# Own-block mirroring extended from six to all eight block rows of a graph attention kernel

**Profiler page.** The page is one execution under the profiler, slowest core; times in us unless marked ns, Lnnn a source line. Parts: engine busy times, 40 slices in busy tenths (PEclk is TensorE's granted clock), DMA queues, the critical chain, the costliest instruction groups (busy, mean ns, idle before and its releaser), DMA issues.

```text
span 857.6 us, 15070 instructions
## 1 busy us (share of the span) xinstructions
PE 830.8 (97%) x5830; PEld 577.0 (67%) x5830; DVE 616.6 (72%) x1721; ACT 338.8 (40%) x427; POOL 30.5 (4%) x44
## 2 busy tenths in 40 slices
PE   6889999999999999999999999999999999999995
PEld 5766666666677767777777788885555555555585
DVE  3889976796797788689788796997455555555565
ACT  4899787766665565554544122221000000000000
POOL 1110000000000000000000000000000000000000
PEclk9999999999999999999999999999999999999999
DMA  8855999898989999999999998860211111111000
GB/s 307 269 188 172 281 301 317 262 317 244 283 254 312 244 263 241 285 259 265 252 252 228 229 188 169 168 130 10 50 41 25 32 44 25 31 44 25 26 26 26
DMA packets 198471, 151.87 MB, mean 177 GB/s; under 512 B 159872, under 2 KB 175872, under 8 KB 190208
## 3 DMA queue, kind: packets, MB, share of 16 engines
q1 hardware_dynamic: 198128, 150.65, 65.8%
q10 hardware_dynamic: 272, 0.26, 0.1%
HBM read 76.94 MB, written 35.91 MB: 132 GB/s over the span
## 4 chain that ended last, share of the span: by engine, by line
issue 89%; DVE 4%; PE 3%; ACT 2%; POOL 1%; DMA 1%; POOLq 0%; DVEq 0%; ACTq 0%
PE ps L510 1%; DVE mask L966 1%; PE ps L499 1%; DVE values L1043 1%; DVE mask L961 1%; PE ps L524 1%; ACT similar L774 1%; ACT square_junk L765 1%; DMA Ph<-in_L_gnn_W_dram 1%; ACT edges L784 0%; DVE exps_split L1073 0%; DVE Ph L1101 0%; POOL rstd L472 0%; DVE Pl L1101 0%; DVE mask L995 0%
## 5 line engine op out<-in xcount | busy, mean ns | idle before, releaser
L625 PE MATMUL ps<-values,Ph 128*128 128x257 f16 x1024 | 279.0, 272 | 1.7 <-ACT sums L849 1.7
L627 PE MATMUL ps<-values,Ph 128*128 128x256 f16 x1024 | 280.0, 273 | 0.0
L629 PE MATMUL ps<-values,Pl 128*128 128x257 f16 x1024 | 278.3, 272 | 0.0
L672 PE MATMUL ps<-mask,values 128*128 128x512 f16 x896 | 195.7, 379 | 0.4 <-DVE mask L995 0.4
L582 PE MATMUL ps<-similar 128*128 128x512 f16 (+2 forms) x864 | 188.0, 366 | 2.7 <-DVE exps_split L1073 2.7
L995 DVE TENSOR_SCALAR mask<-words 128x512 uint16<-128x512 uint16 (+1 forms) x544 | 127.6, 278 | 50.5 <-PE ps L672 46.3
L672 PEld LDWEIGHTS ps<-mask,values 128*128 128x128 f16 x896 | 87.6, 98 | 103.6 <-DVE mask L995 0.9
L822 ACT ACTIVATE ps<-ps,exp_bias 128x1024 f32<-128x1024 f32 (+5 forms) x80 | 76.1, 951 | 161.1 <-PE ps L582 161.1
L582 PEld LDWEIGHTS ps<-similar 128*128 128x128 f16 x864 | 82.7, 98 | 80.7 <-DVE exps_split L1073 3.8
L784 ACT ACTIVATE edges<-adj_in,minus_half 128x2048 uint8<-128x2048 int32 x64 | 128.6, 2010 | 16.8 <-DMA adj_in<-in_adj_dram 16.8
L1073 DVE TENSOR_TENSOR exps_split<-ps,exps_split 128x1024 f16<-128x1024 f32 (+5 forms) x80 | 84.3, 1054 | 62.4 <-ACT exps_split L833 61.9
(11 more groups left out here) (113 smaller groups left out, 566.7 us busy)
## 6 DMA issues: line engine op xcount, KB each, us to landing
adj_in<-in_adj_dram SPq DMA_DIRECT2D x64, 1024.0 KB, 6.6
kept_exps<-exps_split SPq DMA_DIRECT2D x112, 256.0 KB, 3.8
X<-in_x_dram SPq DMA_DIRECT2D x8, 512.0 KB, 5.0
out_dram<-similar SPq DMA_DIRECT2D x7, 512.0 KB, 2.9
mirror_in<-kept_exps SPq DMA_TRANSPOSE x130, 4.2
exps_split<-in_x_dram SPq DMA_DIRECT2D x4, 512.0 KB, 4.2
mirror_in<-in_x_dram SPq DMA_DIRECT2D x4, 512.0 KB, 4.9
kept_exps<-exps_split SPq DMA_DIRECT2D x6, 192.0 KB, 2.8
```

Of the source, the lines that this page charges most:

```text
L625: nc.tensor.matmul(out_ps[:, t, 0:D + 1], hi, row[:, 0:D + 1], start=first and kk == 0, stop=False, skip_group_check=True)
L627: nc.tensor.matmul(out_ps[:, t, 0:D], hi, row[:, LOW:LOW + D], start=False, stop=False, skip_group_check=True)
L629: last = nc.tensor.matmul(out_ps[:, t, 0:D + 1], lo, row[:, 0:D + 1], start=False, stop=end and kk == 1, skip_group_check=True)
L672: last = nc.tensor.matmul(ps[:, k, :], x1s[:, ds(jb, 1), at:at + P].rearrange("p o n -> p (o n)"), mask16[:, b, :], start=first and b == 0 ...
```

**Starting point.**

| what | value |
|---|---|
| time, median of 3 runs | 860.45 us (859.35 to 862.93) |
| the profiled execution's own time | 859.25 us |
| its span in the profile | 857.6 us |
| TensorE matmul (PE) busy | 830.8 us (97%), 5830 matmuls |
| VectorE (DVE) busy | 616.6 us (72%) |
| ScalarE (ACT) busy | 338.8 us (40%) |
| granted TensorE clock | 0.998 |
| hardware DMA queue 1 | 65.8% of 16 engines' span |
| score matmuls, L582 | 864, busy 188.0 us |
| loads of `mirror_in` by transposing DMA | 130, 4.2 us to landing |

**Reference program.**

```python
def _L0_gnn_ref(h, adj, W):              # h = x (4096 x 256), adj 4096 x 4096
    Wh = h @ W.T
    norms = jnp.linalg.norm(Wh, axis=1, keepdims=True)
    sim = Wh @ Wh.T / (norms * norms.T + EPS)          # symmetric
    mask = (adj > 0) | jnp.eye(N, dtype=bool)          # not symmetric
    alpha = jax.nn.softmax(jnp.where(mask, sim, -jnp.inf), axis=1)
    return alpha @ Wh
...
x = _layernorm(x + _L0_gnn_ref(x, adj, L0_gnn_W), axis=-1)
x = _layernorm(x + _L1_gnn_ref(x, adj, ...), axis=-1)   # mean over neighbours, two linear layers, relu
return x
```

**Change tried.** One constant is raised, so that the block rows 6 and 7 treat their own diagonal block as rows 0 to 5 do.

```diff
-OWN_ROWS = 6
+OWN_ROWS = 8
```

**Effect.** New time over old: 1.0042, so close to no change.

| what | before | after |
|---|---|---|
| time, median of 20 runs | 859.96 us (858.07 to 864.83) | 863.67 us (860.0 to 869.93) |
| ratio after to before | | 1.0042, 95% interval 1.0024 to 1.0060 |
| the profiled execution's own time / its span | 859.25 / 857.6 us | 866.88 / 865.1 us |
| VectorE busy | 616.6 us | 617.0 us |
| loads of `mirror_in` / all packets | 130 / 198,471 | 136 / 202,600 |

The change costs 3.6 us (0.42% of 860). The profiled execution of the changed kernel is one of its long ones, 3.2 us over its median, so its trace shows the loss larger than the median has it.

The account below looks back on a forecast made before the run. The prediction took TensorE to bound rows 6 and 7: 3.8 us saved by shorter score matmuls, less 0.3 us given back at VectorE, makes 3.5 us, so 860.45 - 3.5 = 857.0 us, between 854.8 and 860.3.

Parts of the forecast that it names:

- TensorE bounds the rows, so columns come off the end: Rows 6 and 7: TensorE is always busy, so shorter score matmuls save 1.9 us a row, 3.8 us in all.
- tight place: Row 7, chunk 2: first masked unit needed at 562.3, ready at 561.5; slack 0.8 us, 0.3 us taken off the gain.
- the operands still arrive in time: Rows 6 and 7: condition for the 3.8 us saving, that TensorE's inputs come when needed despite six added stores and loads.
- VectorE comes out even: Rows 6 and 7: two more products in each of six units, offset by shorter lower halves and products; counted as even.
- The gain of row 6 "isn't lost": Row 6's gain of 1.9 us survives row 7's chunk 2, since VectorE runs off TensorE's buffers and moves forward with it.
- The way to the other side: DMA queues: six late loads each stop TensorE 1.5 us, 9 us lost against 3.8, 865.6 us; slower by over 0.5%: 0.09.

**Why the prediction was wrong.**

**The main cause.** The change made the kernel 0.42% slower (0.24 to 0.60%) mainly because the added stores and transposed loads of block row 6 went into SyncE's queue, which was already full for most of that row: its DMAs held it for 43.9 of 52.7 us. Three stores of 0.57 us and three loads of 1.22 us are 5.4 us of issue more (4.9 net, as three block stores right behind own-block stores took 0.42 us instead of 0.57). From the row's first block store to its last, pauses over 0.15 us came to 3.3 us before and to 0.4 us after. The last block store of the row went out 6.5 us after its data were ready (0.03 us before), and with it the loads and the transposition of mask words that row 7 begins with. TensorE then stood 5.4 us, and ran the next unit at a granted clock of 0.50 for another 2.4 us, in the profiled execution. With the twelve transfers added to the kernel before, and nothing reading them, the time rose by 0.44% (0.24 to 0.64%). With ten stores of rows 6 and 7 issued by ScalarE instead of SyncE, and the same bytes moved, the changed kernel took 859.04 us, level with before (ratio 0.9995, 0.9976 to 1.0013).

The Trainium skill says in DMA: Bandwidth & Descriptors (Issuing engines are not separate DMA queues) that DMAs of all issuers share the same 16 DMA engines, and that a second issuer saves only the time to initiate a DMA, "usually small relative to the DMA itself". The first half fits the run with ten stores moved to ScalarE, where the DMA engines stayed as full (0.97 of the time from 520 to 540 us, 0.93 with all stores on SyncE). For the second: SyncE's stores in rows 6 and 7 of the changed kernel held its queue for 0.34 to 0.57 us and landed 2.1 to 4.5 us after issue, so each is small beside its DMA; but seven of the ten stood ahead of words that TensorE came to wait for, and moving the ten took 4.0 us off the kernel.

**TensorE bounds the rows, so columns come off the end.** The prediction said that TensorE was busy in every microsecond, which was true of rows 6 and 7 before, and took 3.8 us for the shorter matmuls. With the shortened scores alone (no transfers and no added products) rows 6 and 7 each took 1.9 us less in the trace, as summed, but the kernel was only 1.8 us faster (0 to 3.6). The sign and the rows are right; 3.8 us lies just outside the interval of the time, and that difference isn't explained.

**The step that failed.** The prediction charged nothing for the twelve transfers, apart from 0.3 us for a tight place at VectorE, and held that "the operands still arrive in time". That step was mis-sized by far: the twelve transfers cost 3.8 us (2.1 to 5.5) when measured alone. The prediction asked whether the DMA engines were full, which they were (95% from 540 to 560 us), and priced that only as the unlikely other side. It did not look at the queue that issues them. The rows for it were in the trace before: in each of row 6's chunks after the first, six transposing loads in 8.5 to 9.2 us and a store, with pauses of 0.4 to 1.8 us between them.

**The tight place was another one.** The prediction counted when TensorE needs a chunk's first masked unit (the start of its scores, 1.3 us for six of them, three units of 2.64 us) and when VectorE has it ready; it found 0.8 us of slack at row 7's chunk 2, and took 0.3 us off for it. With the shortened scores alone TensorE waited for nothing there. At chunk 0, by the same count, the need came at 529.33 + 1.3 + 3 x 2.64 = 538.5 us and VectorE's delivery at 537.6 us, 1.0 us of slack, and there VectorE had already stood 3.65 us for a DMA. This slack stood behind a DMA wait, and it went when the queue got longer: in the changed kernel that wait was 7.55 us.

**VectorE comes out even.** The prediction counted the two added products against shorter ones, and that was right: 617.0 us busy after, 616.6 before. That the gain of row 6 "isn't lost" since VectorE moves forward with TensorE was wrong: with row 6 alone changed the kernel took 865.5 us against 859.5, the largest loss of all. In that trace row 6 was 1.9 us shorter and row 7 6.1 us longer. SyncE did not move forward with the two.

**The way to the other side.** The prediction's way to a slower kernel, with a chance of 0.09 for over 0.5%, had each of six loads cost TensorE 1.5 us, 865.6 us in all. The side and DMAs that come late were right, the mechanism wasn't: one stall at the start of row 7, for mask words behind the loads, carried most of the loss.

**What stays open.** With the last words packed a row earlier the changed kernel took 861.35 us, about 2 us less, with intervals that overlap; late own-block loads, which are what that trace shows, may be the rest. The transfers alone cost 3.8 us and the shortened scores alone gain 1.8 us, together a loss of 2.0 where the change lost 3.6; the intervals cover the difference, and VectorE's waits for own-block loads may be in it. Four of the ten stores moved to ScalarE had been on SyncE before the change as well, and what they alone are worth wasn't measured. Even with the stores on ScalarE the gain isn't collected: by the ratios the kernel is 1.4 us above the shortened scores alone, with a stall of 2.2 us left at the start of row 7 in its trace.

**What to carry to other kernels.**

Before work is traded for a transfer, read the issuing engine's queue in that stretch as one reads an engine: add up what each DMA holds it, look for its pauses, and follow what stands behind the new entries to its next use. If the queue has few pauses, a small transfer costs its issue time to everything behind it, and for the transposing loads here that was 1.2 us for one tile as for three. Issue what can be issued from an idle engine (here it was the stores), or leave the work where it is. Look too at the end of the stage, where a late item is needed at once: a loss made over a whole row was paid there in one stall, and time that TensorE saved ahead of the stall only made it wait longer.

**What the runs showed of the hardware.**

- An own-block load held SyncE's queue 1.20 us (median) when it brought one tile and 1.24 us when it brought three, a full block load 1.25 us. What a transposing DMA costs its issuer hardly depended on its size here. Single ones held it for 2 us and more.
- TensorE's granted clock fell to 0.50 behind waits of 5.4, 4.3, 2.8 and 2.2 us at the start of row 7, so that the unit of 24 matmuls after them took 5.07, 4.31, 4.32 and 4.26 us instead of 2.64. In the second and third case the first matmuls still ran at full speed (0.27 to 0.28 us) before the clock fell. A wait of 3.0 us at 165 us, in the changed kernel with the words packed earlier, left the clock at 1.00, so the length of a wait alone doesn't tell whether it falls.
- Start to start, matmuls of 128 and 512 columns took 57 and 216 ns. The Trainium skill gives 55.6 and 215.7 ns at 2.4 GHz (TensorE: Matmul & The Clock Gate, Wait — 56ns, not 53.3ns?); the trace agrees.
